# Moving the rotary attention's weight preparation into the combine before it, and one causal copy from VectorE to ScalarE

## Chip, cores and metric

The kernel runs on one core of a Trainium2 chip. The metric is the device time of one execution in microseconds (us); lower is better. The kernel before was timed three times: 1331.98, 1333.5 and 1337.03 us, median 1333.5.

## What is computed

The input is 16 batches of 256 tokens with 128 features. Four layers are applied, each as x + layer(layernorm(x)):

1. `a`: causal attention, 16 heads of 8, with a learned bias by relative position.
2. `f1`: a mixture of 16 experts. Each expert picks 32 tokens of each batch by softmax score, applies a gated GELU network and adds its result, weighted, back to these tokens; a shared network runs on all tokens.
3. `b`: full attention, 16 heads of 64, with rotary embedding of 32 of the 64 dimensions of each head.
4. `f2`: the same expert layer again, with the same weights.

```python
x = x + _L0_attn_a_ref(_layernorm(x), Wq, Wk, Wv, Wo, bo, rel_emb)
x = x + _L0_ffn_ref(_layernorm(x), gate_w, Wg, Wu, Wd, Ws_g, Ws_u, Ws_d)
x = x + _L0_attn_b_ref(_layernorm(x), Wq, Wkv, Wout, bout)   # rope on q and k
x = x + _L0_ffn_ref(_layernorm(x), ...)
```

## The kernel before

All tokens stay in SBUF (`tokens`) through the whole program. Each engine has its own instruction stream, and the streams meet by semaphores, all written out by hand. A layer consists of one or several blocks. At the end of a block all engines meet in a barrier; then the block's semaphores are cleared, and one more barrier follows (`semaphores`, L25). A block that held two such groups of semaphores pays for two clearings and barriers.

**Causal attention** (L89 to L582) works by units: one unit is one batch and one group of four heads, so there are 64 units of index g = 0 to 3 in 16 batches. The engines are skewed by software. In one unit TensorE does the scores of this unit (L295), then attention times values of the unit two back (L307, `attend_v`), one piece of the next batch's preparation (g = 0 transposes the normalised tokens, L268; g = 1 projects queries and keys; g = 2 projects values), the first of four transposes of the probabilities of the unit before (L313), the transpose of the output of the unit two back (L320, `turn_o`) and the other three transposes. VectorE adds the bias and takes the minimum in four pairs of instructions (L504, L507, `add_bias` 0 to 3). Between pairs 1 and 2 it copies the output of `attend_v` from PSUM to SBUF (L515, `copy_o`), and in g = 0 makes the low part of the transposed tokens (L492). Between pairs 2 and 3 it divides by the row sums (L521, L525, `normalise`), which needs `turn_o`. ScalarE does the exponentials and copies transposed probabilities (L439) and other small tiles (L402, L408, L415, L421). GpSimd subtracts the minimum of two heads (L235, after `add_bias` 1) and, in g = 3, normalises the tokens of a later batch (L200 to L217), which g = 0 of the next batch transposes.

**The expert layer** ends with a block `combine` (L1202). VectorE builds 64 scatter tiles (L1222, `mix`), one for every group q of four batches and expert e, into a ring of eight; TensorE applies each with 16 small matmuls (L1239). VectorE adds the results of group q-1 to `tokens` between the tiles of the second half of group q (L1215), and those of the last group at the end. ScalarE, GpSimd and SyncE have nothing to do in this block.

**Rotary attention** (L1244 to L1684) begins with its own loads: SyncE issues seven DMAs (L1317 to L1323). The query and key weights come in a part of 512 columns and one of 1536, the value weights in one of 1024. Matmuls run on weights split in a high part (`w_hi`, a rounding copy) and a low part (`w_lo`, the rest). ScalarE scales the queries' columns and makes `w_hi` (L1522, L1524), VectorE makes `w_lo` (L1644), each part in turn. Meanwhile batch 0 is normalised (L49 to L67), transposed (L1385) and split (L1533, L1604). TensorE then projects head groups 0 and 1 (L1405 to L1407, 12 matmuls of 256 columns for each) and the values (L1396 to L1398, two pieces of three matmuls of 512 columns). VectorE multiplies by the cosines and swaps neighbours (L1610, L1611), GpSimd multiplies by the sines and adds (L1345, L1348, `turn`), and ScalarE copies the part that isn't rotated (L1544) and the values (L1538). Then the loop of units begins with the scores (L1431), the maxima (L1617) and the exponentials (L1551). In the loop each engine does a fixed order of pieces; scores of a unit wait for `turn` and for the exponentials of the unit before.

## Time and profile before

| | us |
|---|---|
| three timed runs | 1331.98, 1333.5, 1337.03 |
| the profiled execution, its own time | 1333.17 |
| its span, first to last instruction | 1331.3 |
| TensorE busy | 1226.0 (92%) |
| VectorE busy | 928.8 (70%) |
| ScalarE busy | 773.8 (58%) |
| GpSimd busy | 769.5 (58%) |

The profiled execution took 1.9 us more than its span: what lies before the first and behind the last instruction. The stages follow each other without overlap: causal attention to about 313 us, the first expert layer to 514.6 us (its combine from 482), rotary attention to about 1100 us, the second expert layer to the end. Views used below give rows of three kinds. A row of the timeline is: start us, duration us, engine, line, operation, output<-inputs, shape, count, and in brackets how long the engine had sat idle before and what released it. A row of stretches is: the stretch, its length, for each engine the busy time and number of instructions, TensorE's granted clock (1.00 is 2.4 GHz, 0.50 is 1.2 GHz), the DMA engines' share, GB/s. A row of grouped instructions is: line, engine, operation, tiles, shape, count, busy us, mean ns, idle before and releaser.

### The profile page before, as it was taken

Reading aid. Unit: us, or ns where it says so; the run is one execution under the profiler, and the core shown is the slowest. Engines: PE = TensorE matmul, PEld = TensorE weight load, DVE = VectorE, ACT = ScalarE, POOL = GpSimd, SP = SyncE. Lnnn points to the kernel's source line nnn. Section 1 sums busy time; section 2 is a strip of 40 time slices with the busy share of each in tenths; the row PEclk is TensorE's granted clock in tenths of the full one; section 3 lists DMA queues with packets and bytes.
Section 4 is the critical chain, followed back from the end, with each engine's and each line's share of the span. In section 5 each row is a group of like instructions: output and inputs, shape, how many; then the busy total and the mean of one; then the engine's idle time right before and its main releaser. Section 6 shows DMA issues by size and latency. Waiting matters only on the chain. (4 is left out here: it accounts for less than half of the span.)

```text
span 1331.3 us, 37497 instructions
## 1 busy us (share of the span) xinstructions
PE 1226.0 (92%) x12970; PEld 981.8 (74%) x12970; DVE 928.8 (70%) x2979; ACT 773.8 (58%) x2157; POOL 769.5 (58%) x875
## 2 busy tenths in 40 slices
PE   5999999996989997899999999999999996989996
PEld 3666666665857886787877787888887874866886
DVE  3888888885574466777777777777777764575456
ACT  3888888884554312666676666666666663545320
POOL 4566665554463302777877777777877874444210
PEclk9999999997989998999999999999999998989998
DMA  8000000000002202000000000000000000001302
GB/s 152 2 1 0 0 0 0 0 1 18 2 24 80 83 6 84 1 1 2 1 0 0 0 0 0 0 0 0 0 0 0 0 1 17 2 25 56 90 22 66
DMA packets 32643, 24.63 MB, mean 18 GB/s; under 512 B 4107, under 2 KB 31148, under 8 KB 32556
## 3 DMA queue, kind: packets, MB, share of 16 engines
q1 hardware_dynamic: 30220, 21.95, 6.2%
q10 hardware_dynamic: 2336, 1.57, 0.7%
q8 instruction: 48, 0.79, 0.2%
q14 instruction: 39, 0.32, 0.1%
HBM read 21.02 MB, written 2.49 MB: 18 GB/s over the span
## 5 line engine op out<-in xcount | busy, mean ns | idle before, releaser
L1551 ACT ACTIVATE b_prob<-b_S,b_shift 128x256 f32<-128x256 f32 x512 | 236.8, 482 | 196.9 <-DVE b_shift L1617 196.9
L1354 POOL TENSOR_TENSOR b_prob<-b_prob,b_r_sum 128x512 f32<-128x512 f32 x256 | 260.7, 1039 | 126.7 <-DVE b_r_sum L1624 126.3
L1617 DVE TENSOR_REDUCE b_shift<-b_S 128x2 f32<-128x512 f32 x256 | 158.8, 682 | 62.7 <-PE b_S L1431 62.6
L235 POOL TENSOR_TENSOR a_prob<-a_prob,a_shift 128x256 f32<-128x256 f32 (+1 forms) x128 | 103.2, 827 | 115.4 <-DVE a_shift L507 115.4
L1440 PE MATMUL b_K<-identity,b_prob 128*128 128x128 f32 x1024 | 134.4, 277 | 6.5 <-DVE b_o_t L1636 3.4
L1440 PEld LDWEIGHTS b_K<-identity,b_prob 128*128 128x128 f32 x1024 | 111.5, 141 | 21.7 <-issue 12.4
L1455 PE MATMUL b_K<-b_prob_t,b_v 128*64 128x256 f32 x1024 | 124.7, 385 | 1.7 <-DVE b_prob_t L1629 1.7
L313 PE MATMUL a_K<-identity,a_prob 128*128 128x128 f32 x768 | 117.9, 280 | 7.9 <-DVE a_o L525 7.9
L1551 ACT ACTIVATION_READ_ACCUMULATOR b_prob<-b_S,b_shift 128x1 f32 x512 | 108.8, 213 | 0.0
L507 DVE CUSTOM_DVE_ANT_0 a_prob<-a_S,a_bias 128x256 f32<-128x256 f32 x256 | 107.5, 420 | 0.0
L1455 PEld LDWEIGHTS b_K<-b_prob_t,b_v 128*64 128x64 f32 x1024 | 68.3, 136 | 50.1 <-issue 20.5
L313 PEld LDWEIGHTS a_K<-identity,a_prob 128*128 128x128 f32 x768 | 84.6, 141 | 23.7 <-DVE a_o L525 14.7
L1629 DVE COPY b_prob_t<-b_K 128x512 f32<-128x512 f32 x128 | 87.9, 687 | 16.6 <-PE b_K L1440 10.7
L1014 POOL TENSOR_TENSOR f_w_w_lo<-f_w_w_in,f_w_w_hi 128x512 fp32r<-128x512 f32 x32 | 41.0, 1286 | 93.0 <-ACT f_w_w_hi L1010 93.0
L1165 DVE TENSOR_TENSOR f_e_hid<-f_e_act_g,f_e_U 128x512 f32<-128x512 f32 x64 | 44.0, 688 | 70.4 <-ACT f_e_act_g L1142 70.4
L1142 ACT ACTIVATE f_e_act_g<-f_e_G 128x512 f32<-128x512 f32 x64 | 38.3, 598 | 90.4 <-PE f_e_U L1195 90.4
L439 ACT COPY a_prob_t<-a_K 128x384 f32<-128x384 f32 x192 | 85.3, 480 | 9.0 <-PE a_K L313 8.8
L504 DVE CUSTOM_DVE_ANT_0 a_prob<-a_S,a_bias 128x128 f32<-128x128 f32 x256 | 72.6, 284 | 25.5 <-issue 25.5
L1431 PE MATMUL b_S<-b_rot 32*128 32x256 f32 x1024 | 85.8, 404 | 4.0 <-ACT b_prob L1551 3.4
L1348 POOL TENSOR_TENSOR b_rot<-b_scaled,b_turned 128x512 f32<-128x512 f32 x64 | 81.6, 1276 | 8.4 <-POOL b_turned L1345 6.7
L1345 POOL TENSOR_TENSOR b_turned<-b_swapped,b_turn_s 128x512 f32<-128x512 f32 x64 | 82.4, 1288 | 0.8 <-DVE b_swapped L1611 0.7
L1405 PE MATMUL b_K<-b_xt_hi,b_w_hi 128*128 128x256 f32 x252 | 78.2, 310 | 2.6 <-DVE b_xt_lo L1604 2.6
(225 smaller groups left out, 3230.5 us busy)
## 6 DMA issues: line engine op xcount, KB each, us to landing
f_w_w_in<-wg SPq DMA_DIRECT2D x32, 128.0 KB, 2.2
f_w_w_in<-wu SPq DMA_DIRECT2D x32, 128.0 KB, 2.3
f_w_w_down<-wd SPq DMA_DIRECT2D x32, 128.0 KB, 2.2
out<-tokens SPq DMA_DIRECT2D x1, 2048.0 KB, 8.7
a_bias<-a_bias_by_distance SPq DMA_DIRECT2D x16, 64.0 KB, 4.2
a_bias<-a_bias_by_distance ACTq DMA_DIRECT2D x16, 64.0 KB, 7.4
b_w_in<-b_wqk SPq DMA_DIRECT2D x1, 768.0 KB, 5.1
b_w_in<-b_wv SPq DMA_DIRECT2D x1, 512.0 KB
```

Source lines behind the costliest of these rows:

```text
L235: last = nc.gpsimd.tensor_tensor(two, two, shift[:, GH * (g % 2):GH * (g % 2) + 2, t:t + 1].broadcast_to([128, 2, cols.stop - cols.start]) ...
L313: last = nc.tensor.transpose(K[i][:, 128 * c:128 * c + 128], prob[g % 2][:, i, 128 * c:128 * c + 128], ident[:, :])
L439: nc.scalar.copy(prob_t[g % 2][i // 2][:, i % 2, :], K[i][:, 0:CAUSAL]).then_inc(s["pta"], 1)
L507: nc.vector.tensor_tensor_reduce(out=prob[g % 2][:, i, 128:CAUSAL], in0=S[i][:, 128:CAUSAL], in1=bias[:, g, i, :], scale=-SCALE, scalar=BI ...
L1345: nc.gpsimd.tensor_tensor(turned[:, :], swapped[g % 2][:, :], turn_s[:, :], ALU.mult).then_inc(s["tu"], 1)
L1354: nc.gpsimd.tensor_tensor(prob[at][:, :, :], prob[at][:, :, :], r, ALU.mult).then_inc(s["scaled"], 1)
L1431: last = nc.tensor.matmul(S[i][:, N * t:N * t + N], of[rows, g, 128 * t:128 * t + 128], of[rows, g, N:W], start=(part == 0), stop=(part == 1))
L1440: last = nc.tensor.transpose(K[i][:, N * kt + 128 * t:N * kt + 128 * t + 128], prob[at][:, t, 128 * kt:128 * kt + 128], ident[:, :])
L1455: last = nc.tensor.matmul(K[0][DH * e:DH * e + DH, N * p:N * p + N], v[par][:, kt, DH * h:DH * h + DH], prob_t[GH * (g % 2) + i][:, kt, :] ...
L1551: last = nc.scalar.activation(prob[at][:, t, :], S[i][:, N * t:N * t + N], ACT.Exp, bias=shift[:, at, t:t + 1], accum_out=total[:, at, t:t ...
L1617: nc.vector.tensor_reduce(shift[:, at, :], S[i][:, :].rearrange("p (t k) -> p t k", t=NH), AX.X, ALU.max, negate=True).then_inc(s["mx"], 1)
L1629: nc.vector.tensor_copy(prob_t[GH * (g % 2) + i][:, :, :], K[i][:, :].rearrange("p (k q) -> p k q", k=NH)).then_inc(s["ptv"], 1)
```

## The change

In causal attention, `copy_o` moves from VectorE to ScalarE, at the head of each unit's ScalarE work.

A class `RotaryStart` holds the rotary weights and tables. Its buffers are allocated before the first expert layer's combine, and in that combine, on engines that had no work there: SyncE issues the seven loads, ScalarE makes all three high parts and then runs one exponential on a single column, GpSimd normalises batch 0 and makes the low part of the first 512 columns. VectorE, in the third group of the combine, computes mean and variance of batch 0's tokens. The combine then holds a second group of semaphores. In the rotary block GpSimd adds the output bias to batch 0, makes the low part of 1536 columns, turns group 0, makes the low part of 1024 columns, and turns group 1; VectorE makes no low part of the weights any more. TensorE projects head groups 0 and 1, does the first scores, and only then the first two pieces of values. The second combine and the rest of rotary attention stay as they were.

```diff
@@ causal_attention, scalar
+        def copy_o(b, g):
+            unit = GROUPS * b + g
+            act.wait_ge(s["ot"], unit + 1)
+            need(act, s["on"], unit - 1)
+            nc.scalar.copy(o_t[g % 2][:, :], K[3][:, 0:N]).then_inc(s["ots"], 1)
         def iteration(b, par, attend, prep):
             for g in range(GROUPS):
+                if (m := behind(b, par, g, 2)) is not None:
+                    copy_o(m[0], m[2])
                 if g == 0 and prep:
                     high_x(b + 1)
@@ causal_attention, vector
-                if m is not None:
-                    copy_o(m[0], m[2])
@@ RotaryStart
+    def staging(self, ctx):
...
+        self.s = ctx.enter_context(semaphores(self.nc, "b0_", "w0_loaded w1_loaded w2_loaded c_loaded pre hi ready prep mv veps rstd xc xn"))
+    def split_high(self, act):
+        for k, cols in enumerate(self.PARTS):
+            act.wait_ge(self.s[f"w{k}_loaded"], 16)
+            if k < 2:
...
+            self.nc.scalar.copy(self.w_hi[:, cols], self.w_in[:, cols]).then_inc(self.s["hi"], 1)
+    def load_exp(self, act):
+        act.wait_ge(self.s["ready"], 1)
+        self.nc.scalar.activation(self.gate[:, 1:2], self.consts[:, 0:1], ACT.Exp)
+    def low(self, k):
+        cols = self.PARTS[k]
+        return self.nc.gpsimd.tensor_tensor(self.w_lo[:, cols], self.w_in[:, cols], self.w_hi[:, cols].bitcast(F32), ALU.subtract)
+    def norm(self, pool, x):
+        pool.wait_ge(self.s["mv"], 1)
+        rstd_tiles(self.nc, pool, self.mv, self.consts, self.rstd, self.s["veps"], 1).then_inc(self.s["rstd"], 1)
+        self.nc.gpsimd.tensor_tensor(self.centred[:, :, :], x[:, 0:NH, :], self.mv[:, :, 0:1].broadcast_to([128, NH, D]),
+                                     ALU.subtract).then_inc(self.s["xc"], 1)
...
@@ combine
+        @blk.sync
+        def _(sp):
+            early.load(sp)
+        @blk.scalar
+        def _(act):
+            early.split_high(act)
+            early.load_exp(act)
+        @blk.gpsimd
+        def _(pool):
+            early.constants(pool)
+            early.norm(pool, x)
+            pool.wait_ge(early.s["hi"], 1)
+            early.low(0)
@@ combine, vector
+                if early and q == 2 and e == 1:
+                    dve.wait_ge(s["xadd"], 1)
+                    early.means(dve, x)
+                if early and q == 2 and e == 2:
+                    early.variances(dve)
@@ rotary_attention, gpsimd
-        prep_r(0)
-        pool.wait_ge(s["c_loaded"], 64)
         prep_x(0)
-        for g in range(LEAD):
-            turn(0, g)
+        early.low(1).then_inc(s["split"], 1)
+        turn(0, 0)
+        early.low(2).then_inc(s["split"], 1)
+        turn(0, 1)
@@ rotary_attention, tensor
         transpose_x(0)
-        pe.wait_ge(s["split"], 1)
         project(0, 0, 0, K[3], "rp")
         project(0, 0, 1, K[2], "fp")
-        pe.wait_ge(s["split"], 2)
+        pe.wait_ge(s["split"], 1)
         project(0, 1, 0, S[3], "rp")
         project(0, 1, 1, S[2], "fp")
-        pe.wait_ge(s["split"], 3)
-        project_v(0, 0, K[1])
-        project_v(0, 1, S[1])
-        pe.wait_ge(s["vs"], 2)
+        pe.wait_ge(s["flat"], 2)
         pe.wait_ge(s["rv"], 2)
-        pe.wait_ge(s["c_loaded"], 64)
         def iteration(b, par, attend, prep):
             for g in range(GROUPS):
                 if attend:
                     scores(b, g)
+                if isinstance(b, int) and b == 0 and g == 0:
+                    pe.wait_ge(s["split"], 2)
+                    project_v(0, 0, K[1])
+                    project_v(0, 1, K[0])
```

## Rows read from the trace of the kernel before

**Rows 1.** Busy time by stretch: steady causal attention, first combine, rotary start, one microsecond of it.

```profile
55.00:290.00 235.00, 225.36 (x2692) 157.90 (x2687) 205.48 (x1196) 197.79 (x475) 143.88 (x183) 1.00 0.00 1
481.00:514.00 33.00, 30.50 (x1024) 30.30 (x1024) 27.66 (x79) 0.00 (x0) 0.00 (x0) 0.95 0.02 4
514.00:534.00 20.00, 11.17 (x70) 8.96 (x71) 9.01 (x20) 8.19 (x11) 7.74 (x9) 0.74 0.41 136
522.00:523.00 1.00, 1.00 (x7) 1.00 (x7) 0.00 (x0) 1.00 (x1) 0.00 (x0) 0.50 1.07 374
```

**Rows 2.** Timeline of causal attention, from g = 3 over g = 0 to g = 1.

```profile
159.38 1.61 POOL L235 TENSOR_TENSOR a_prob<-a_prob,a_shift 128x256 f32<-128x256 f32 x2 [0.94 <-DVE a_shift L507]
...
162.70 0.61 POOL L214 TENSOR_TENSOR a_xn<-a_centred,a_rstd 128x256 f32<-128x256 f32 x1
...
163.37 0.44 PE L268 MATMUL a_K<-identity,a_xn 128*128 128x128 f32 x2
...
163.85 0.37 ACT L402 CAST a_xt_hi<-a_K 128x256 fp32r<-128x256 f32 x1 [0.32 <-PE a_K L268]
...
164.25 0.42 DVE L492 TENSOR_TENSOR a_xt_lo<-a_K,a_xt_hi 128x256 fp32r<-128x256 f32 x1 [0.20 <-ACT a_xt_hi L402]
```

**Rows 3.** Timeline of causal attention, units g = 1 and g = 2.

```profile
151.08 0.59 ACT L408 COPY a_qk<-a_K 128x512 f32<-128x512 f32 x1 [0.62 <-PE a_K L277]
...
155.45 0.37 ACT L421 COPY a_of_t<-a_K 128x256 f32<-128x256 f32 x1 [0.53 <-PE a_K L285]
...
156.03 0.21 DVE L521 RECIPROCAL a_r_sum<-a_K 128x8 f32<-128x8 f32 x1 [0.23 <-PE a_K L320]
```

**Rows 4.** Timeline of causal attention, a unit of the last batch.

```profile
288.48 0.42 DVE L515 COPY a_o_t<-a_K 128x256 f32<-128x256 f32 x1
...
288.96 0.44 PE L320 MATMUL a_K<-identity,a_o_t 128*128 128x128 f32 x2 [0.39 <-DVE a_o_t L515]
...
289.43 0.21 DVE L521 RECIPROCAL a_r_sum<-a_K 128x8 f32<-128x8 f32 x1
```

**Rows 5.** Timeline, VectorE's first instruction of the combine and of the rotary block.

```profile
482.16 4.49 DVE L1222 TENSOR_SCALAR f_c_mix<-f_iota,f_entry 128x256 f32<-128x256 f32 x13 [1.22 <-PEq L31]
...
515.33 0.49 DVE L49 BATCH_NORM_STATS2 b_stat<-tokens 128x6 f32<-128x128 f32 x2 [0.73 <-PEq L31]
```

**Rows 6.** Timeline, one kind of VectorE instruction alone, then beside GpSimd.

```profile
517.27 0.60 DVE L67 TENSOR_SCALAR b_xn<-tokens,b_mv,b_rstd 128x128 f32<-128x128 f32 x2 [1.17 <-POOL b_rstd L62]
...
539.67 1.27 POOL L1345 TENSOR_TENSOR b_turned<-b_swapped,b_turn_s 128x512 f32<-128x512 f32 x1
539.73 2.63 DVE L67 TENSOR_SCALAR b_xn<-tokens,b_mv,b_rstd 128x128 f32<-128x128 f32 x2 [0.66 <-POOL b_rstd L62]
```

**Rows 7.** Timeline of the rotary start, to the second unit's scores.

```profile
521.15 0.55 PE L1405 MATMUL b_K<-b_xt_hi,b_w_hi 128*128 128x256 f32 x1 [2.57 <-DVE b_xt_lo L1604]
...
523.63 0.41 PE L1407 MATMUL b_K<-b_xt_hi,b_w_lo 128*128 128x256 f32 x1
...
525.33 0.73 POOL L1337 TENSOR_TENSOR tokens<-tokens,b_b_all 128x256 f32<-128x256 f32 x1 [8.10 <-DMA b_b_all<-b_bout]
...
531.34 0.71 PE L1431 MATMUL b_S<-b_rot 32*128 32x256 f32 x8 [0.67 <-ACT b_v L1538]
...
534.14 0.47 ACT L1551 ACTIVATE b_prob<-b_S,b_shift 128x256 f32<-128x256 f32 x1 [1.55 <-DVE b_shift L1617]
...
539.01 1.24 PE L1431 MATMUL b_S<-b_rot 32*128 32x256 f32 x8 [3.38 <-ACT b_prob L1551]
```

**Rows 8.** Instructions grouped by line: low parts on GpSimd, a value copy, a maximum.

```profile
L1014 POOL TENSOR_TENSOR f_w_w_lo<-f_w_w_in,f_w_w_hi 128x512 fp32r<-128x512 f32 x32 | 41.0, 1286 | 93.0 <-ACT f_w_w_hi L1010 93.0
L1041 POOL TENSOR_TENSOR f_g_xs_lo<-f_xn_all,f_g_xs_hi 128x256 fp32r<-128x256 f32 x32 | 23.6, 737 | 2.6
L1538 ACT COPY b_v<-b_K 128x512 f32<-128x512 f32 x63 | 38.5, 610 | 0.5 <-PE b_K L1398 0.5
L1617 DVE TENSOR_REDUCE b_shift<-b_S 128x2 f32<-128x512 f32 x256 | 158.8, 682 | 62.7 <-PE b_S L1431 62.6
```

More of the change, by code:

```diff
@@ L600, in within, with expert_choice_ffn @@
     return not isinstance(b, int) or 0 <= b < count
-def expert_choice_ffn(nc, tag, x, ident, gate_w, wg, wu, wd, ws_g, ws_u, ws_d, tokens, token, owner, batch):
+def expert_choice_ffn(nc, tag, hold, following, x, ident, gate_w, wg, wu, wd, ws_g, ws_u, ws_d, tokens, token, owner, batch):
     E, F, CAP = 16, 256, 32
@@ L1204, in combine @@
+def combine(nc, tag, ctx, x, iota, entry, eo_all, E, CAP, BQ, NQ, early):
     RING = 8
@@ L1282, in rotary_attention @@
     K = [bank(f"K{i}") for i in range(4)]
-    names = ("w0_loaded w1_loaded w2_loaded c_loaded pre hi split ready prep mv veps rstd xn xb xt xth xtl rp rv tu rot fp flat vp vs "
+    names = ("split ready prep mv veps rstd xn xb xt xth xtl rp rv tu rot fp flat vp vs "
              "sc mx ex rc scaled tr pta ptv ot o y xadd")
@@ L1591, in prep_a @@
         def prep_a(b):
-            chain = Chain(dve, s["prep"], 3, b)
+            chain = Chain(dve, s["prep"], 3, b - 1)
             need(dve, s["xb"], b)
@@ L1698, in distance_buckets @@
     return hot
-def load_constants(nc, x, x_in, ident, ident_in):
-    with nc.semaphore("ident_loaded") as loaded, nc.Block() as blk:
-        @blk.sync
-        def _(sp):
-            sp.dma_start(ident[:, :], ident_in).then_inc(loaded, 16)
-            sp.dma_start(x[:, :, :], x_in.rearrange("b (t p) d -> p (b t) d", p=128)).then_inc(loaded, 16)
-            sp.wait_ge(loaded, 32)
 def store(nc, x, out):
@@ L1715, in _, with build @@
             sp.wait_ge(stored, 16)
-def build(nc, t, out, parts=("a", "f1", "b", "f2")):
+def build(nc, t, out):
     with ExitStack() as top:
```

167 lines of the change are left out of this document (87 added, 80 removed).

## The prediction

> **What bounds the kernel now.** I read the stretches first. In steady causal attention TensorE is busy 225 of 235 us at the full clock, VectorE 205 and ScalarE 198: no engine is free, so what counts there is the order of waits, not the busy sum. In the combine TensorE is busy 30.5 of 33 us while ScalarE and GpSimd do nothing at all. In the 20 us where rotary attention starts TensorE is busy 11 us, at a mean clock of 0.74 [rows 1]. So there are three places to price: a copy moved between two loaded engines, work put beside a combine that TensorE sets, and a start in which TensorE mostly waits. The stages meet in barriers, so what one place gains, the end gains, if that place's own last wait gains it.
>
> **Part 1, the causal copy.** VectorE loses 64 copies; a copy takes 0.42 us [rows 4], but instructions of 0.41 us follow each other every 0.34 us [rows 5], so it holds the engine for some 0.33 us. All of it on the path would be 64 x 0.33 = 21 us. I follow one batch instead. In g = 3 GpSimd waits 0.94 us for `add_bias` 1, which stands before the copy, starts at 159.38, and works without a gap until the normalised tokens are there at 163.31. TensorE transposes them at 163.37, ScalarE rounds them at 163.85, and VectorE makes the low part at 164.25, having sat idle 0.20 us for it, in spite of the copy just done [rows 2]. Without the copy it waits 0.33 us more. So from g = 3's scores to g = 0's third `add_bias` the chain runs over GpSimd and holds no copy. In g = 2 VectorE waits 0.23 us for `turn_o` before `normalise` [rows 3]: TensorE's order sets that moment, and the copy was done before. In g = 1 the order is the same. A faster VectorE only waits longer for TensorE there. In a steady batch I find no instant at which the copy's time is passed on: gain 0 for batches 0 to 13.
>
> At the end this cover is gone. The last unit of batch 14 and the four of batch 15 have no tokens to normalise, and TensorE waits for the copy itself: it sat idle 0.39 us at `turn_o`, at 288.96, and `normalise` followed at 289.43 [rows 4]. The gain of a unit can't exceed TensorE's 0.39 us, nor VectorE's 0.33, and is nothing if ScalarE is busy when the product ends; its copy is 0.05 us shorter than VectorE's [rows 3, 4], so I take 0.3. Five units at 0.3: **-1.5 us**.
>
> On ScalarE the copy takes 0.37 us and is put where ScalarE sat idle 0.62, 0.53 and 0.32 us (g = 1, 2, 0) [rows 2, 3]. It fits, by very little in g = 0. Cost 0; if it did not fit, see the slower rival.
>
> **Part 2, the combine.** The loads, the high parts and the exponential run on SyncE and ScalarE, which had nothing here, and have 30 us. TensorE needs a tile each 30.5 / 64 = 0.48 us; VectorE makes one in (4.49 - 0.41) / 12 = 0.34 us and runs up to eight ahead, about 3.8 us [rows 1, 5]. Mean and variance are two instructions of 0.25 us [rows 5], two shorter ones and a wait between: some 0.9 us, inside that lead.
>
> GpSimd is the risk. A tensor_scalar of VectorE took 0.30 us alone, but two of them took 2.63 us while GpSimd ran: each came out only when a GpSimd instruction of 1.27 us had ended [rows 6]. The scatter tiles are the same kind of instruction, SBUF to SBUF in f32. GpSimd will run four instructions of norm, an estimated 0.6 us each by its row in causal attention, and 1.29 us of low part, 3.7 us in all [rows 2, 8]. If VectorE gets one tile between each two of them, it makes 5 or 6 tiles in 3.7 + 5 x 0.34 = 5.4 us, where TensorE wants 11; the lead left after mean and variance is about six. So TensorE stalls between 0 and 1.5 us. I take **+0.5 us**, nearer to the low end since tiles keep their lead unless each GpSimd instruction wins the race.
>
> The Trainium skill, SBUF — State Buffer, section Who interferes with whom, has this as a rule: tensor_scalar in a 2-port mode and a GpSimd instruction exclude each other for a whole instruction. The trace agrees with the two rows named; by that rule alone, with each GpSimd instruction first, the term would be the upper end and not my 0.5.
>
> **Part 3, a barrier.** The combine now closes two groups of semaphores. The one place with two, the experts' end, kept VectorE idle 1.22 us; the end of the combine, with one, 0.73 us [rows 5]. So +0.5 us: the rotary block starts at 515.8 instead of 515.3.
>
> **Part 4, the rotary start.** Before, the chain is: loads, splits, first projections 521.15 to 524.04, low part of 1536 columns, projections, low part of values, value copies, scores at 531.34, exponentials at 534.14, second unit's scores at 539.01. The last load kept GpSimd waiting 8.1 us, to 525.33 [rows 7]. All loads and half of the splits leave this chain. After, by engine:
>
> TensorE transposes at 515.85; the rounding starts 0.48 us later, takes 0.37, and the low part 0.42 [rows 2], so projections start at 517.3. Twelve matmuls took 2.9 us at half clock [rows 1, 7]: done at 520.2. GpSimd adds the bias (0.73) and makes 1536 low columns. 256 columns took 0.74 us and 512 1.29 us [rows 8], which is 3.5 us by the slope and 3.9 us by tripling: done at 520.1 to 520.5, about when TensorE arrives. So VectorE's old work is not slower on GpSimd than the wait was worth. TensorE's next twelve matmuls take 2.9 us, or half of it at full clock: 521.9 to 523.3; the flat copy adds 0.6. GpSimd turns group 0 in 2 x 1.27 us [rows 6] and is ready at 522.9. First scores at 523.0 to 523.9, eight us earlier than before.
>
> The exponentials gain less, since the value work now stands between. The scores took 534.14 - 531.34 - 0.68 = 2.1 us [rows 7, 8]: done at 525.1 to 526.0. The low part of 1024 columns is done at 525.4. Two value pieces have the columns of twelve small matmuls, 1.5 us at full clock, done at 526.9 to 527.6; the second copy, 0.61 us [rows 8], stands ahead of the exponentials: they start at 527.7 to 528.4. The group-1 turn ends at 528.1, well before the second scores want it. I take 528.1 against 534.14: **-6.0 us**, Part 3 included. From there the order of all engines is the old one: the second scores come 4.87 us after the first exponentials as before [rows 7], and nothing later waits for a load. If the clock is still at half during the scores, they take about twice as long: 530.0, and -4.2.
>
> The exponential's table load stood beside the maxima (ScalarE then waited 1.55 us more [rows 7]), so moving it saves nothing before, but would cost time after; in the combine it is covered by an idle ScalarE.
>
> **Sum.** -1.5 + 0.5 - 6.0 = -7.0 us. From the profiled execution's own 1333.17 us (span 1331.3 and 1.9 around it) that is 1326.2; it lay 0.3 us below the median of the runs shown, so I say 1326.5.
>
> **Rivals.**
> *A smaller gain, 1329.* TensorE stalls in the combine by 1.5 us and the half clock lasts over the first scores (-4.2), so -4.2 + 1.5 - 1.5 = -4.2, or less where the stall also lowers the clock for a while. For: the clock was at half for about half of the start before, and each GpSimd instruction held VectorE [rows 1, 6]. Against: TensorE has fewer gaps after than before.
>
> *The copy counts in steady units, 1322.* If GpSimd's chain has slack that I don't see, g = 3 passes on its 0.3 us: 14 batches x 0.3 = 4.2 us more. For: VectorE is at 87% and `normalise` in g = 3 waits for nothing. Against: VectorE's idle 0.20 us at the low part in g = 0 [rows 2].
>
> *Slower, 1342.* ScalarE's copy does not fit its gap. It then stands ahead of the tiles that TensorE waits for (g = 0's rounding has 0.32 us of idle time for a copy of 0.37). It decides once each of the 64 copies costs 5.5 / 64 = 0.09 us on the path, the rest of the sum being -5.5; at 0.3 us in the 48 units of g = 0 to 2 it costs 14.4, +8.9 in all. For: the thin margin. Against: the gaps in g = 1 and 2, and that the matrix product it waits for ends before them.
>
> *The start doesn't shorten, 1332.* The loop's first units could be set by GpSimd, which has taken over low parts, so that only the copy's 1.5 us remains. Against: its work ends at 528.1 by the rows, before it is wanted.
>
> **How the numbers follow.** Forecast 0.56, smaller gain 0.18, copy counts 0.12, slower 0.07, no shorter start 0.07. Less than 0.5% (6.7 us) can't be told from no change when this kernel is measured. The forecast's own range is 1324.5 to 1328.5 and lies across that bound (1326.8), with a little more than half of it below. Faster by more: 0.56 x 0.6 + 0.12 = 0.46. Slower by more: 0.05. Within: 0.49. The range for 8 in 10 takes in half of the rival with steady gain and the smaller gain: 1322 to 1331.
>
> **What would show it.** Right: causal batches as far apart as before, the last five units shorter by 0.3; tiles of the combine at 1 us and more while GpSimd runs, and TensorE's idle time in the combine up by at most 1.5 us; the rotary block's first instruction 0.5 us later behind the combine's last; first scores 7.2 to 8.1 us behind it, first exponentials at 11.9 to 12.6; from there to the end the same length. Wrong: a batch of causal attention with another length, an exponential's table load behind the first scores, TensorE waiting for GpSimd's turn or low part by more than 0.5 us.

## The result, and the profile after

The median of the kernel before was 1333.17 us (20 executions, 1330.02 to 1338.21), that of the changed kernel 1329.64 us (20 executions, 1325.37 to 1333.56). The ratio is 0.9965, 95% interval [0.9954, 0.9975]: 4.7 us faster, between 3.3 and 6.1. Timed again beside other kernels it gave 1327.81 against 1333.83, 0.9953 [0.9936, 0.9971]: 6.3 us faster, between 3.9 and 8.5. The forecast was 1326.5, with 1322 to 1331 as its range. Both measurements (0.35% and 0.47% faster) fall in the prediction's middle case, a change of less than 0.5%, to which it gave 0.49.

The profiled execution of the changed kernel took 1332.14 us (span 1330.4), 2.5 us above its own median; that of before lay on its median. A stage's length in one trace therefore says more than the span.

Busy time of TensorE's 235 us of causal attention, the first combine and the rotary start with the 16 us of it that matter, each as in [rows 1] (stretch; its length; busy time of PE, weight loads, VectorE, ScalarE, GpSimd with instruction counts; granted clock; DMA share; GB/s):

```profile
55.00:290.00 235.00, 224.83 (x2695) 158.38 (x2691) 189.04 (x1143) 211.94 (x528) 143.83 (x183) 1.00 0.00 1
482.00:517.00 35.00, 31.52 (x1024) 30.83 (x1024) 29.45 (x83) 5.79 (x7) 3.67 (x7) 0.95 0.24 81
519.00:535.00 16.00, 12.14 (x70) 9.42 (x70) 6.25 (x16) 2.80 (x6) 11.60 (x9) 0.68 0.01 2
```

Causal attention: VectorE's busy time fell by 16 us, ScalarE's rose by 14, and TensorE did the same work in the same 235 us. That is the copy changing engines, and nothing gained by it in the steady batches. The combine has the new work in it and is longer. The rotary start no longer loads anything (DMA share 0.01 for 0.41 before). Its clock of 0.68 is no lower than before: over 518 to 540 us it is 0.74 against 0.73. But the half clock now lies elsewhere. Before it covered the projections and was over at 528 us, ahead of the scores; now it begins at about 522 us and covers the scores.

Timeline of causal attention, the low part in g = 0 and `normalise` in g = 1 and 2, then a unit of the last batch (start, busy time, engine, line, operation; in brackets the idle time ahead of it and its releaser), against [rows 2, 3, 4]:

```profile
163.69 0.36 ACT L445 COPY a_o_t<-a_K 128x256 f32<-128x256 f32 x1
...
164.55 0.43 DVE L500 TENSOR_TENSOR a_xt_lo<-a_K,a_xt_hi 128x256 fp32r<-128x256 f32 x1 [0.57 <-ACT a_xt_hi L402]
...
169.70 0.21 DVE L523 RECIPROCAL a_r_sum<-a_K 128x8 f32<-128x8 f32 x1 [0.43 <-PE a_K L320]
...
174.10 0.21 DVE L523 RECIPROCAL a_r_sum<-a_K 128x8 f32<-128x8 f32 x1 [0.56 <-PE a_K L320]
...
288.66 0.36 ACT L445 COPY a_o_t<-a_K 128x256 f32<-128x256 f32 x1
289.07 0.44 PE L320 MATMUL a_K<-identity,a_o_t 128*128 128x128 f32 x2
```

VectorE's idle time grew where the copy had been: from 0.20 to 0.57 us ahead of the low part, from 0.23 to 0.56 ahead of `normalise` in g = 2. It waits for the same things as before, only longer.

Timeline of the first combine on TensorE, then the second combine of the same execution, which loads nothing beside it. Before, the first one was 1024 rows without a break, 30.50 us long:

```profile
484.21 10.10 PE L1342 MATMUL f_c_Y<-f_eo_all,f_c_mix 32*128 32x128 f32 x293 [2.41 <-DVE f_c_mix L1320]
495.27 3.85 PE L1342 MATMUL f_c_Y<-f_eo_all,f_c_mix 32*128 32x128 f32 x128 [0.97 <-issue]
499.28 17.58 PE L1342 MATMUL f_c_Y<-f_eo_all,f_c_mix 32*128 32x128 f32 x603 [0.16 <-issue]
...
1288.34 30.50 PE L1342 MATMUL f_c_Y<-f_eo_all,f_c_mix 32*128 32x128 f32 x1024 [2.41 <-DVE f_c_mix L1320]
```

The first combine is now 32.65 us long, from 484.21 to 516.86. TensorE stands in it twice with no releaser ("issue"), and in the second combine never. Both have the half clock for some three of their first five microseconds, as the first combine of before.

VectorE and GpSimd in the same combine, then VectorE's last add:

```profile
500.53 4.14 DVE L1320 TENSOR_SCALAR f_c_mix<-f_iota,f_entry 128x256 f32<-128x256 f32 x6
...
500.76 0.20 POOL L60 TENSOR_TENSOR b_rstd<-b_mv,b_consts 128x2 f32<-128x2 f32 x1 [16.93 <-DVE b_mv L1266]
503.20 1.32 POOL L1250 TENSOR_TENSOR b_w_lo<-b_w_in,b_w_hi 128x512 fp32r<-128x512 f32 x1
...
516.89 1.42 DVE L1313 TENSOR_TENSOR tokens<-tokens,f_c_Y 128x256 f32<-128x256 f32 x4 [2.15 <-PE f_c_Y L1342]
```

Timeline of the rotary start, to the second unit's scores, against [rows 7]:

```profile
519.53 0.41 PE L1471 MATMUL b_K<-identity,b_xn 128*128 128x128 f32 x2 [2.67 <-PEq L31]
520.56 3.47 POOL L1250 TENSOR_TENSOR b_w_lo<-b_w_in,b_w_hi 128x1536 fp32r<-128x1536 f32 x1
520.86 0.38 PE L1491 MATMUL b_K<-b_xt_hi,b_w_hi 128*128 128x256 f32 x1 [0.92 <-DVE b_xt_lo L1676]
...
524.08 0.58 PE L1491 MATMUL b_S<-b_xt_hi,b_w_hi 128*128 128x256 f32 x1 [0.95 <-POOL b_w_lo L1250]
...
527.69 1.23 PE L1517 MATMUL b_S<-b_rot 32*128 32x256 f32 x8 [0.68 <-ACT b_flat L1618]
...
532.62 0.59 ACT L1612 COPY b_v<-b_K 128x512 f32<-128x512 f32 x1 [4.99 <-PE b_K L1484]
533.35 0.47 PE L1482 MATMUL b_K<-b_w_hi,b_xt_hi 128*128 128x512 f32 x1 [0.77 <-ACT b_v L1612]
534.33 0.59 ACT L1612 COPY b_v<-b_K 128x512 f32<-128x512 f32 x1 [1.12 <-PE b_K L1484]
534.81 0.48 ACT L1625 ACTIVATE b_prob<-b_S,b_shift 128x256 f32<-128x256 f32 x1
...
539.70 1.24 PE L1517 MATMUL b_S<-b_rot 32*128 32x256 f32 x8 [2.99 <-ACT b_prob L1625]
```

Counted from the combine's last product to the second scores, the start took 25.9 us before and takes 22.8 now. Two things in it were not in the forecast at all or only as a rival: TensorE waits at 533.35 for ScalarE's first value copy, and the scores from 527.69 on run at half clock.

### The profile page after: what moved, and what is told of

Its sections match the earlier page's. It is cut to its first block and busy times, and to the rows that moved or that the text cites. A ratio compares the mean times of both kernels' runs of the same rounds, so it can differ in the third digit from the quotient of the medians.

```text
span 1330.4 us, 37519 instructions
## 1 busy us (share of the span) xinstructions
PE 1228.7 (92%) x12970; PEld 984.0 (74%) x12970; DVE 906.3 (68%) x2910; ACT 791.5 (59%) x2222; POOL 778.2 (58%) x882
## 5 line engine op out<-in xcount | busy, mean ns | idle before, releaser
L313 PEld LDWEIGHTS a_K<-identity,a_prob 128*128 128x128 f32 x768 | 84.7, 141 | 25.9 <-DVE a_o L527 15.0
L1701 DVE COPY b_prob_t<-b_K 128x512 f32<-128x512 f32 x128 | 88.0, 687 | 16.4 <-PE b_K L1526 9.6
L1517 PE MATMUL b_S<-b_flat 32*128 32x256 f32 x1024 | 80.0, 382 | 0.0
```

The lines of the kernel that those rows point to most:

```text
L313: last = nc.tensor.transpose(K[i][:, 128 * c:128 * c + 128], prob[g % 2][:, i, 128 * c:128 * c + 128], ident[:, :])
L1517: last = nc.tensor.matmul(S[i][:, N * t:N * t + N], of[rows, g, 128 * t:128 * t + 128], of[rows, g, N:W], start=(part == 0), stop=(part == 1))
L1701: nc.vector.tensor_copy(prob_t[GH * (g % 2) + i][:, :, :], K[i][:, :].rearrange("p (k q) -> p k q", k=NH)).then_inc(s["ptv"], 1)
```

## The experiments

Theory A is the prediction's sum, corrected by what the trace showed: the causal part as forecast; a stall of TensorE in the combine that the bulk loads bring; a start that is shorter by what was forecast, less a wait at the value projections and less the half clock over the scores. Rival B says that the copy counts in every causal unit and gives the whole gain. Rival C says that the stalls in the combine come from the other engines' work on the same memory, GpSimd's above all.

Single kernels differ by less than their intervals in several of the comparisons, so each verdict names what it rests on, time or trace. One table first, with every kernel's time against the kernel before timed beside it (the interval in brackets), and what its trace shows: the length of the first combine on TensorE with its "issue" idle time, and the start of first scores, first exponentials and second scores after the rotary stage's first transposes.

| kernel | time | combine (issue) | scores | exponentials | second scores |
|---|---|---|---|---|---|
| before | 0 | 30.50 (0) | +13.4 | +16.2 | +21.1 |
| complete change | -4.7 [-6.1, -3.3] | 32.65 (1.13) | +8.2 | +15.3 | +20.2 |
| e9, the same again | -6.3 [-8.5, -3.9] | 32.22 (0.98) | +8.2 | +15.5 | +20.4 |
| e1 causal copy alone | -1.3 [-3.1, 0.5] | 31.33 (0.15) | +13.9 | +16.7 | +21.6 |
| e2 values first | -1.5 [-3.3, 0.4] | 33.03 (2.41) | +12.7 | +16.4 | +21.3 |
| e3 table in place | -3.9 [-5.6, -2.0] | 32.91 (2.25) | +7.4 | +14.1 | +18.9 |
| e4 no value wait | -6.7 [-9.2, -4.0] | 32.42 (2.63) | +7.4 | +11.6 | +16.5 |
| e5 paced loads | -6.7 [-8.8, -4.4] | 31.00 (1.00) | +8.2 | +15.4 | +20.3 |
| e6 before, with loads | +2.3 [0.3, 4.1] | 32.49 (0.89) | +13.8 | +16.6 | +21.5 |
| e7 filled gaps | -6.8 [-9.5, -4.0] | 32.34 (2.23) | +7.1 | +12.4 | +17.3 |
| e8 exponentials first | -7.3 [-10.3, -4.5] | 32.07 (2.23) | +8.2 | +12.7 | +20.0 |
| e10 finer pieces, no wait | -6.1 [-8.5, -3.7] | 31.13 (0.72) | +7.9 | +12.0 | +16.9 |
| e11 and filled gaps | -7.3 [-9.6, -4.9] | 31.41 (1.80) | +7.4 | +11.7 | +16.6 |
| e12 and low parts | -6.5 [-9.1, -4.0] | 32.44 (0) | +6.7 | +11.0 | +15.9 |

### e1: the causal copy alone

```diff
 # in the kernel before: copy_o on ScalarE ahead of the unit's other work, gone from VectorE
+                if (m := behind(b, par, g, 2)) is not None:
+                    copy_o(m[0], m[2])          # nc.scalar.copy
-                if m is not None:
-                    copy_o(m[0], m[2])          # nc.vector.tensor_copy
```

> The kernel before with the first part alone: the copy of the 128x256 output tile in the causal stage sits on ScalarE ahead of its other work of the unit, not on VectorE. Theory (the prediction's part 1): the batches that are in full swing stay 17.8 us apart, since VectorE only idles where the copy was, and the last five units come 0.3 us nearer each other; the kernel is 0.5 to 2 us faster. Rival A (the copy counts in each steady unit): units 0.08 to 0.1 us shorter, 5 to 6 us faster in all, which would also be the whole of the measured 4.7 us of the complete change. Rival B (ScalarE has no gap for it): units longer, slower by up to 9 us.

Measured: 1333.54 against 1334.37, -1.3 us by the ratio. In the trace `turn_o` of the last batch stands at 290.26, 294.08 and 297.89, 3.8 us apart where the units of before were 4.15 us apart. The interval reaches neither rival B's -5 to -6 nor the slower rival's +9: both are gone. It can't tell -1.5 from zero; the traces can. From the scores of one steady unit to the stage's last projection it took 162.74 us in the two kernels with the old copy (148.43 to 311.17 before, 148.64 to 311.38 in e6), and 161.68 to 161.80 in all twelve with the copy on ScalarE: 1.0 us is gained, all of it at the end. Three of the last distances between `turn_o` shrink by 0.3 each (4.49, 4.15 and 4.14 to 4.14, 3.83 and 3.81); the next hardly changes (4.15 to 4.08), and the one after it grows (3.95 to 4.17). How late the stage as a whole stands differs by up to 1.5 us from execution to execution (that unit's scores at 148.43 to 149.94), so its end alone doesn't show the gain: the last projection began at 311.66 in e1 and at 310.48 in the complete change, against 311.17 before.

### e6: the kernel before, with the loads alone

```diff
+    @blk.sync                      # in before's first combine; nobody reads `idle`
+    def _(sp):
+        for a, b, part in zip(at, at[1:], of):
+            sp.dma_start(idle[:, a:b], part).then_inc(s["idle"], 16)
...
```

> The kernel before, with nothing else changed than that SyncE loads the same seven parts (2.7 MB) into a buffer that nobody reads at the start of the first combine; the rotary stage still loads its own. Theory (instruction fetch behind bulk loads): TensorE stands 1 to 2.6 us with the reason 'issue' in this combine, where before it had one unbroken row, and the kernel is slower by that. Rival (work of ScalarE, VectorE or GpSimd): no such stall and the same time within 0.5 us.

Measured: +2.3 us [0.3, 4.1]. Timeline of its first combine on TensorE:

```profile
482.83 10.16 PE L1253 MATMUL f_c_Y<-f_eo_all,f_c_mix 32*128 32x128 f32 x293 [2.42 <-DVE f_c_mix L1236]
493.89 21.43 PE L1253 MATMUL f_c_Y<-f_eo_all,f_c_mix 32*128 32x128 f32 x731 [0.89 <-issue]
```

The break comes after the same 293 rows as in the complete change, and the combine is 2.0 us longer than before's, although ScalarE and GpSimd do nothing in it. C falls: 2.7 MB of loads are enough. Where do they meet TensorE? The DMA queues of before and of the complete change, 480 to 516 and 480 to 500 us (queue and kind; packets, MB, share of 16 engines):

```profile
q8 instruction: 8, 0.13, 1.4%
q14 instruction: 1, 0.01, 0.1%
```

```profile
q1 hardware_dynamic: 1904, 2.69, 38.9%
q8 instruction: 3, 0.05, 1.1%
q14 instruction: 1, 0.01, 0.4%
```

Instructions too come by DMA, in packets of 0.13 MB / 8 = 16 KB. Before's 36 us hold nine of them, while TensorE's combine, written out row by row, runs its 1024 products and as many weight loads, and VectorE some 80 instructions. The Trainium skill, Runtime: NRT & Kernel Launch, section Instruction fetch mechanics, says the same of size and way (each sequencer fetches its next 16 KB through a DMA queue of its own) and that crossing such a block is mostly hidden. The trace of before agrees (no break in 1024 rows); beside saturated DMA engines it is not hidden, 0.9 to 2.6 us here. That the late packet is TensorE's own is not seen in a releaser, but the places of the breaks say it. The eight packets of queue q8 over 1024 products make 128 products a packet. In all traces the breaks of the first combine stand behind product 165, 293, 421, 677, 804 or 932, and nowhere else: each a multiple of 128 from the others, within one product.

The price also depends on the clock. The second combine of a trace, which has no loads, took 28.87 us at the full clock in eight traces (e4 to e9, e11, e12; 29.70 in e1), and 30.3 to 31.0 with the half clock near its start in before, the complete change, e3 and e10. Against 28.87, the first combine was 3.2 to 4.2 us longer in the traces with the full clock there (e2, e3, e4, e7, e8); against 30.5 it was 1.7 to 2.2 longer in those with the half clock (the complete change, e6, e9). Small breaks with "issue" also occur without loads, 0.15 us in e1's first combine (31.33 us in all) and twice 0.25 in e2's second, which took 32.3 us with the half clock near its start and nothing loaded beside it. So one combine of sixteen without loads was as long as those with loads, and a single length says little. What sets the loads apart is that all eight combines with the seven loads issued at once were at least 1.7 us longer, each with a break of 0.9 to 1.5 us while or just after the loads ran; without loads no break is longer than 0.26.

### e5: the loads paced

```diff
-            sp.dma_start(self.w_in[:, cols], part).then_inc(...)      # seven loads at once
+        for j, (to, of, done) in enumerate(pieces):                   # eleven, 64 to 256 KB
+            if j:
+                sp.wait_ge(used, 5 * j)
+            sp.dma_start(to, of).then_inc(self.s[done], 16)
```

> The complete change, but SyncE issues the combine's loads in eleven pieces of at most 256 KB, each after five more of the 64 mixes have been used (about 2.4 us apart), instead of seven at once. In the traces of the complete change and of the three variants TensorE stood in the combine without a releaser ('issue') 1.1 to 2.6 us, right behind the stretch in which the loads kept the DMA engines over 0.9 busy; before the change it never did. Theory (fetching TensorE's own instructions goes over the same DMA engines and comes late behind the bulk loads): those stalls vanish, TensorE's combine is 1.1 to 2.6 us shorter, and the kernel is 1 to 2.5 us faster than the complete change. Rival (the stalls come from something else that the combine now does, as the work of ScalarE and GpSimd on the same memory): the stalls stay, within 0.5 us.

Measured: -6.7 us [-8.8, -4.4]. First combine on TensorE:

```profile
482.87 23.20 PE L1345 MATMUL f_c_Y<-f_eo_all,f_c_mix 32*128 32x128 f32 x804 [2.42 <-DVE f_c_mix L1323]
506.37 3.85 PE L1345 MATMUL f_c_Y<-f_eo_all,f_c_mix 32*128 32x128 f32 x128 [0.30 <-issue]
510.92 2.95 PE L1345 MATMUL f_c_Y<-f_eo_all,f_c_mix 32*128 32x128 f32 x92 [0.70 <-issue]
```

31.0 us at the full clock, where the unpaced ones took 32.1 to 33.0: 1.1 to 2.0 us shorter. The stalls did not vanish as the theory had it; they shrank and moved towards the end of the loads. Against 28.87 us without loads 2.1 remain. The time moves in the right direction, but its interval overlaps that of the complete change: the trace bears this verdict, not the time.

### e4: the second value projection without its wait

```diff
-            if isinstance(b, int) and b == 0:
+            if isinstance(b, int) and b == 0 and c != 1:
                 need(pe, s["vs"], c)
```

> The complete change, but the second value projection of the first batch no longer waits for ScalarE's copy of the first one; its own bank is free. Theory: TensorE's 0.77 us of waiting there go, the second copy follows the first at once, and the first exponentials come at +14.3 to +14.6 instead of +15.3 after the block's start; the kernel is 0.6 to 1.0 us faster than the complete change. Rival: the half clock of TensorE in this stretch takes its place (the projection itself ends hardly sooner, or the second scores are what counts), gain under 0.3 us.

Measured: -6.7 us [-9.2, -4.0]. Timeline, first scores, second value projection, value copies, first exponentials:

```profile
524.70 0.71 PE L1517 MATMUL b_S<-b_rot 32*128 32x256 f32 x8 [1.05 <-POOL b_rot L1434]
527.60 0.39 PE L1482 MATMUL b_K<-b_w_hi,b_xt_hi 128*128 128x512 f32 x1
...
527.80 1.28 ACT L1612 COPY b_v<-b_K 128x512 f32<-128x512 f32 x2 [3.53 <-PE b_K L1484]
528.97 0.48 ACT L1625 ACTIVATE b_prob<-b_S,b_shift 128x256 f32<-128x256 f32 x1
```

The exponentials come 11.6 us after the transposes, not 14.3 to 14.6 as expected. The wait gave its 0.77 us and more, since both copies now run as one group. The rest is the clock: here it was back at full before the first scores (eight products in 0.71 us, not 1.23), by chance, as e3 and e9 show. This is the prediction's own picture of the start: no wait there, full clock over the scores, exponentials at 11.9 to 12.6. It comes true once those two are granted. But the scores now wait 1.05 us for GpSimd's `turn`, where in the complete change they waited 0.68 for ScalarE's copy: with TensorE at the full clock it is GpSimd's work that sets the first scores, which the prediction had named as a sign of being wrong.

### e9: the complete change once more

> The complete change once more, on the same chip as the three variants that follow, to have its time beside theirs and a second trace. Theory: 4.7 us faster than before within 1.5 us; TensorE stands 1 to 2.7 us with the reason 'issue' in the first combine; its clock in the rotary stage's start falls to half at about +2 us, and whether it is back before the first scores differs from execution to execution, which alone moves the first exponentials between about +13 and +15.3 us. Rival (the half clock over the first scores belongs to this kernel's instruction order): the same +15.3 again.

Measured: -6.3 us; +8.2, +15.5, +20.4, clock 0.68 over 519 to 535 us, all as in its first trace. Alone, that would speak for the rival, that the half clock belongs to this order. But e3, e4, e5, e8 and e10 have the same order of TensorE's instructions up to the scores, and three of them (e3, e4, e10) got the full clock for them, two (e5, e8) the half. The theory stands, on those, though two traces of the same kernel did not show the variation.

### e3: the exponential's table loaded in place

```diff
             early.split_high(act)
-            early.load_exp(act)
```

> The complete change without the one exponential on a constant that makes ScalarE load its table in the combine. Theory: the 1.28 us of the load then stand between the second value copy and the first exponential of the rotary stage, +1.0 to +1.3 us. Rival: ScalarE has time for it (it waits for the value projection there), 0 to +0.3 us.

Measured: -3.9 us [-5.6, -2.0]. ScalarE:

```profile
530.65 0.59 ACT L1611 COPY b_v<-b_K 128x512 f32<-128x512 f32 x1 [1.12 <-PE b_K L1483]
531.26 1.28 ACT L1624 ACT_TABLE_LOAD   x1
532.55 0.47 ACT L1624 ACTIVATE b_prob<-b_S,b_shift 128x256 f32<-128x256 f32 x1
```

The load stands squarely between copy and exponential; without it the exponentials would follow at 531.1, so it costs 1.4 us. The time, 0.8 to 2.4 us behind the complete change's two, agrees within its interval. Scores here had the full clock, which is why the exponentials still come earlier (+14.1) than in the complete change (+15.3).

### e2: the value projections ahead of the first scores

```diff
+        pe.wait_ge(s["split"], 2)
+        project_v(0, 0, K[1])
+        project_v(0, 1, K[0])
         pe.wait_ge(s["flat"], 2)
...
-                    project_v(0, 0, K[1])      # was behind scores(0, 0)
-                    project_v(0, 1, K[0])
```

> The complete change, but the two first value projections of the rotary stage stand ahead of the first scores again, as before the change. Theory: the low parts of the value weights are what comes last there (GpSimd ends them some 9.4 us after the block's first instruction), so the first scores move from +8.2 to about +13 us after the block's start and the first exponentials from +15.3 to +17 to +18; of that the kernel keeps 1.5 to 2.5 us. Rival (the order is worth nothing, as the value copies stand ahead of the exponentials on ScalarE anyway and only change places with them): within 0.5 us of the complete change.

Measured: -1.5 us [-3.3, 0.4], so 3 to 5 us slower than the complete change by the medians of the ratios, with intervals that meet at -3.3 or lie apart. TensorE waits 3.21 us for the low part of the value weights; the scores move to +12.7, the exponentials to +16.4. Against the complete change that is 1.1 us of position. The direction is as the theory had it, the size is not: the trace gives less than the 1.5 to 2.5 us expected, the time more. This trace lies 4.6 us above the median of its kernel, with the slowest combine of all (33.03). The order is worth 1 us or more.

### e8: the first exponentials ahead of the value copies

```diff
                     exps(b, g, 1)
                     exps(b, g, 2)
+                if isinstance(b, int) and b == 0 and g == 0:
+                    copy_v(0, 0, 0, K[1])       # were ahead of the loop
+                    copy_v(0, 0, 1, K[0])
```

> The variant without the second value projection's wait, and in it ScalarE takes the first three pairs of exponentials of the rotary stage ahead of the first two value copies. Theory (the copies stand in the way of the exponentials): the first exponentials come 0.4 to 0.6 us behind the end of the first scores' maximum instead of 1.5 us, but the first unit's last exponentials, for which the second scores wait, come hardly sooner, as ScalarE does the same work up to there: 0 to 0.8 us faster than the variant without the wait. Rival (the first unit's exponentials are the chain): 1 to 1.5 us faster than it.

Measured: -7.3 us [-10.3, -4.5], the same as e4 within the interval. TensorE behind the first scores:

```profile
533.83 0.47 PE L1482 MATMUL b_K<-b_w_hi,b_xt_hi 128*128 128x512 f32 x1 [2.45 <-ACT b_v L1612]
...
537.17 0.71 PE L1517 MATMUL b_S<-b_rot 32*128 32x256 f32 x8 [1.69 <-ACT b_prob L1625]
```

The exponentials do start at once behind the maximum, but TensorE now waits 2.45 us for the copies. From the end of the first scores to the second scores it takes 8.1 us, in e4 7.1. Not 0 to 0.8 us faster but 0.9 slower over that stretch: both sides were wrong, as both looked at ScalarE's queue and not at who waits for the copies.

### e7: TensorE's gaps filled

```diff
+        def keep_warm(count):
+            for k in range(count):
+                nc.tensor.matmul(S[0][:, :], w_hi[:, 0:128], w_hi[:, 0:512], start=True, stop=True)
+        keep_warm(1)
         transpose_x(0)
+        keep_warm(3)
...
```

> The complete change with 21 additional TensorE products of 128x512 whose results nobody reads: nine behind the combine's last, one ahead of the transposes at the start of the rotary stage, three behind them, four behind each pair of projections. They only fill gaps. Theory (TensorE's granted clock is at half from about 2 us into the rotary stage because it stood before it): the clock stays at 1.00 over projections and first scores, these take 2.1 instead of 3.8 us, and the first exponentials come 1.5 to 2.5 us earlier than in the trace of the complete change; over many executions, some of which had the full clock there anyway, 0.5 to 2 us faster. Rival (the additional products stand in the way of the real ones, or the clock falls nevertheless): 0 to 1.5 us slower.

Measured: -6.8 us [-9.5, -4.0], 0.5 to 2 us better than the two of the complete change, within the intervals. By stretches:

```profile
515.00:535.00 20.00, 15.26 (x104) 11.39 (x101) 9.11 (x24) 6.27 (x19) 13.07 (x11) 1.00 0.00 1
```

The granted clock stayed at 1.00 where the complete change had 0.50 from 522 to 531 us. Scores ran at full clock, exponentials came at +12.4 in spite of the value wait. The price: the nine products behind the combine ended so late that the next block's first transposes began 3.8 us behind the last useful product, not 2.7. After the next gap (2.99 us of idle time ahead of the second scores) the clock fell again, and these ran at half. e11 and e12, which fill that gap too, had 1.00 from 516 to 540 us; each of the eleven traces without such products fell to 0.50 in the start.

### e10, e11, e12: together

e10 is e4 with the loads in 19 pieces, 128 KB or less but for the cosine and the sine table, which stayed whole at 256 KB each against what the expectation says; e11 adds five filling products behind the combine, three, four and four at the start, and eight ahead of the second scores; e12 also moves low parts:

```diff
             early.constants(pool)
+            pool.wait_ge(early.s["hi"], 2)
+            for k in range(4):
+                early.low(slice(512 * k, 512 * k + 512))
             early.norm(pool, x)
-            pool.wait_ge(early.s["hi"], 1)
-            early.low(0)
...
-        early.low(1).then_inc(s["split"], 1)
         turn(0, 0)
```

> The complete change with three terms of the same kind mended in part: the loads of the combine in 19 pieces of at most 128 KB, one after each 2.75 mixes used, and the second value projection without its wait. Theory (the gains of the two single variants, about 2 us each against the complete change, add up, as they lie one after the other): 3 to 4 us faster than the complete change, 'issue' stalls under 0.6 us in the combine. Rival (what one gives, the other gives too): 2 us.

> As the one before, and with additional TensorE products of 128x512 that nobody reads: five behind the combine's last, three behind the rotary stage's first transposes, four behind each pair of first projections, and eight in the gap ahead of the second scores. Theory: the clock stays at 1.00 through the second scores, which take 2.1 instead of up to 3.9 us; 1 to 2.5 us faster than the variant without them, and the second scores start at +15.5 to +17 us after the first transposes. Rival (the additional products delay the real ones by as much as the clock gives): within 0.5 us.

> As the one before, and GpSimd makes the low parts of all query and key weights in the combine, in four instructions of 512 columns ahead of the norm, instead of one there and the other 1536 columns at the start of the rotary stage. Theory: the second projections and the first scores no longer wait for GpSimd, first scores 0.5 to 1 us earlier after the block's start; VectorE loses 3 to 4 us against its undisturbed pace in the combine while GpSimd is at work, which the lead of eight mixes (3.8 us) just covers: 0 to 1 us faster. Rival (the price forecast for the interference of GpSimd and VectorE falls due after all): TensorE waits 0.5 to 3 us for mixes in the combine, 0.5 to 2 us slower.

Measured: -6.1, -7.3 and -6.5 us, beside the complete change's -6.3 on the same chip. None is told from it. In the traces the second scores come at +16.9, +16.6 and +15.9 us, where they came at +20.2, and the combines of e10 and e11 take 31.1 and 31.4 us. The "issue" time of e11, 1.80 us, is no better than in the complete change: finer pieces did not cure it, though two large pieces were left (the second was issued at 499.03, and a break of 0.94 us ended at 503.11). So by the traces each is 4 to 5 us shorter from the combine's start up to there, by the times at most 1 us. Part of this is that the traces of the complete change lie 2.3 to 2.5 us above its medians and those of e11 and e12 about 2 below theirs. The rest stays open: e10's trace lies on its median and shows the gain all the same.

e12 settles the other disputed price, that of GpSimd against VectorE in the combine. VectorE, GpSimd and TensorE:

```profile
483.96 20.76 PE L1345 MATMUL f_c_Y<-f_eo_all,f_c_mix 32*128 32x128 f32 x656 [2.42 <-DVE f_c_mix L1323]
...
498.89 4.95 DVE L1323 TENSOR_SCALAR f_c_mix<-f_iota,f_entry 128x256 f32<-128x256 f32 x6
...
499.86 5.10 POOL L1252 TENSOR_TENSOR b_w_lo<-b_w_in,b_w_hi 128x512 fp32r<-128x512 f32 x4 [16.28 <-ACT b_w_hi L1245]
...
505.17 11.23 PE L1345 MATMUL f_c_Y<-f_eo_all,f_c_mix 32*128 32x128 f32 x368 [0.45 <-DVE f_c_mix L1323]
```

Over 7.5 us of GpSimd's work, twice as much as in the complete change, VectorE fell behind so far that TensorE waited for a mix. One wait of 0.45 us stands in the rows, but that is not all: the combine took 32.44 us without any "issue" time, 1.9 more than the 30.50 of before at the same clock, and its last 368 products took 11.23 us where the undisturbed pace (28.87 us for 1024) makes that 10.4. So the lead was used up and the price is near 2 us: the rival is borne out, and the theory, that the lead just covers it, is not. With half the work, in the complete change, TensorE never waits for a mix, and e6's combine, in which GpSimd does nothing, is as long (32.49 against 32.65).

## Why the prediction was right and wrong, by its steps

**Part 1, -1.5.** The mechanism held: steady batches as long as before (17.8 us between the same scores), VectorE's idle time longer by a third of a microsecond, units 3.8 us apart instead of 4.15 at the end. The size was too high, 1.0 us for 1.5: three of the five units gained their 0.3, the next 0.07, and the one after it lost 0.2. In this trace 0.7 of it shows at the stage's end, as the stage stood 0.3 us later throughout.

**Part 2, +0.5.** Its mechanism was right and its price zero: six tiles in 4.14 us while GpSimd ran, up to 1.36 us for one against 0.42, as the exclusion has it, but the lead swallowed it. With twice the work (e12) it didn't, and cost near 2 us. And the term missed what mattered. The step that failed is the sentence that loads and high parts "had nothing here, and have 30 us", priced at nothing. It took SyncE's queue for free because nobody used it, and did not ask what else goes over the DMA engines. TensorE's instructions do. Measured: +2.15 in the trace, +2.0 in e6's trace, +2.3 [0.3, 4.1] in e6's time.

**Part 3, +0.5.** VectorE's last add ended at 518.31, the next block began at 519.49: 1.18 us against 0.73 before, +0.45.

**Part 4, -6.0.** First scores 8.2 us after the block's first instruction, just outside the forecast of 7.2 to 8.1. GpSimd's 1536 columns took 3.47 us (forecast 3.5 to 3.9), 1024 took 2.35, the waits for GpSimd were 0.95 us (over the 0.5 that I had named as a sign of error) and later none. From the scores on it missed: exponentials at 15.3, forecast 11.9 to 12.6. The list of engines' work had the value projections' 1.5 us in it, but not the wait written in `project_v`, that the second projection needs the first copy: 0.77 us of idle time and a copy out of step, some 1.2 us together. The trace of before had it to read, at the same place in the old order:

```profile
529.73 0.47 PE L1396 MATMUL b_S<-b_w_hi,b_xt_hi 128*128 128x512 f32 x1 [0.77 <-ACT b_v L1538]
```

The other 1.7 us is the half clock over the scores (527.7 to 531.5, 3.8 us for 2.1). The prediction had this case, with -4.2, but gave it to a rival of 0.18. From the combine's last product to the second scores the trace shows -3.0; without wait and with full clock (e4) -6.7.

**The sum.** -0.7 + 2.15 - 3.0 = -1.6 by the first trace, with Part 3 inside the last term, and -4.7 and -6.3 measured. So the sum of the trace falls short by 3 to 5 us. Some 2 us of that can be shown. Between the causal stage's last product with values and the experts' first down product, almost all of it code that the change doesn't touch, the two traces of the changed kernel took 107.0 and 107.4 us (so did e2 and e12, 107.9 and 107.0), those of before, e1, e6 and seven more 105.0 to 105.4. The stretch in question, before and then after:

```profile
358.00:368.00 10.00, 9.39 (x81) 9.39 (x82) 8.19 (x27) 4.66 (x8) 2.34 (x2) 1.00 0.01 2
```

```profile
358.00:368.00 10.00, 10.00 (x75) 10.00 (x74) 6.70 (x24) 4.04 (x7) 1.83 (x2) 0.84 0.01 2
```

The clock fell there (0.83 to 0.85) in the four traces with 107 us and more and in none of the ten others. That leaves 1 to 3 us that no trace locates. The mean clock of whole executions says where to look. The two profiled executions had 0.972 and 0.973, the medians of their kernels' runs are 0.974 and 0.976, and within one kernel an execution whose mean clock is higher by 0.001 is about 0.9 to 1.0 us shorter (the slope over 20 and 12 executions of the changed kernel, and over 29 of before). So the profiled executions of the changed kernel lost, by estimate, 2 to 3 us more to the half clock than the usual one, which is about the gap. At which place, over the first scores or elsewhere, can't be seen. The higher clock is also part of the gain over before: in the second measurement the medians were 0.976 against 0.973, by the same slope some 3 of the 6.3 us. That the shorter waits of the change raised it is likely and not shown.

Nearness of 1326.5 to the measured 1327.8 to 1329.6 is then partly luck: a stall of 2 us that wasn't foreseen, a missed wait of about 1 and a half clock of 1.7 that was given to a rival stand against a mean clock of the usual execution that nobody forecast. *A smaller gain, 1329* named the time of the first measurement and one of its two causes, the half clock; its stall came from another place than it said.

## What to carry to other kernels

Before you call a transfer free because its queue is idle, look in the list of DMA queues for the instruction queues, and at how many written-out instructions the busiest engine runs meanwhile: a bulk load beside an unrolled loop costs, and by the traces it costs less in pieces. Compare the mean clock of the profiled execution with that of the timed ones before you add up its stages. When work moves in front of a chain, go through each wait written in the functions that are called there, not only through busy times; for each copy ask which engine waits for it. Where an engine's clock is at half in a gap-filled start, price both levels as two cases of equal standing.

## What the runs showed of the hardware that I had not expected

- 2.7 MB of loads issued at once, with the DMA engines 0.9 to 1.0 busy for some 6 us, made TensorE's combine 1.7 to 2.2 us longer where its clock was at half at the beginning, and 3.2 to 4.2 us where it was full. TensorE's breaks fell on a grid of 128 products, which is one 16 KB packet of instructions.
- The same instructions from the same order got the full clock for the first scores in e3, e4 and e10 and half in the complete change, e5, e8 and e9. With 21 products that nobody reads it stayed at 1.00 from 515 to 535 us.
- A combine without loads took 28.87 us at full clock in eight traces (29.70 in a ninth) and 30.3 to 31.3 where some three of the first five microseconds were at half, once 32.3.
- Among the executions of the changed kernel, and among those of before, one whose mean granted clock was higher by 0.001 was about 1 us shorter.
- VectorE made six tiles in 4.14 us beside 3.7 us of GpSimd's work, and six in 4.95 us of which 4.0 lay beside four instructions of 1.3 us; alone, at 0.34 us each, it makes six in 2.0. A lead of eight tiles covered 3.7 us of GpSimd's work; with 7.5 us of it TensorE lost near 2 us.
